# Unread matmuls in every round of a recurrent scan stage, and its last gradient left out

**Trace summary.** The page is one execution under the profiler, slowest core; times in us unless marked ns, Lnnn a source line. Parts: engine busy times, 40 slices in busy tenths (PEclk is TensorE's granted clock), DMA queues, the critical chain, the costliest instruction groups (busy, mean ns, idle before and its releaser), DMA issues. The chain is left out here.

```text
span 1127.6 us, 15143 instructions
## 1 busy us (share of the span) xinstructions
PE 1030.4 (91%) x5736; PEld 797.1 (71%) x5736; DVE 682.4 (61%) x1496; ACT 331.7 (29%) x603; POOL 249.2 (22%) x318
## 2 busy tenths in 40 slices
PE   6899999999999999997899998588999974899997
PEld 5688888888888888886678887344444432787885
DVE  7666666766666666665497776144445454356566
ACT  4334343433334333332342220211112111322220
POOL 2222222222222222220101001413333225111011
PEclk9999999999999999999999999855555556799999
DMA  9300000000000000000300000143322220000000
GB/s 298 103 1 1 2 1 1 1 1 1 1 1 1 1 1 1 2 1 19 125 1 1 1 1 1 39 103 75 76 66 56 65 49 19 1 10 15 15 15 23
DMA packets 32888, 33.59 MB, mean 30 GB/s; under 512 B 6441, under 2 KB 26674, under 8 KB 32818
## 3 DMA queue, kind: packets, MB, share of 16 engines
q1 hardware_dynamic: 32818, 32.64, 10.4%
HBM read 24.24 MB, written 8.39 MB: 29 GB/s over the span
## 5 line engine op out<-in xcount | busy, mean ns | idle before, releaser
L393 POOL TENSOR_TENSOR rope_sum<-rope_cos,rope_sin 128x512 f32<-128x512 f32 x80 | 115.4, 1442 | 258.2 <-DVE rope_sin L514 258.2
L783 PE MATMUL proj<-wo_sb,attn_out_t 128*128 128x256 f32 x512 | 113.2, 379 | 0.7 <-issue 0.7
L429 ACT ACTIVATE rope_exp<-rope_sum 128x512 f32<-128x512 f32 x80 | 50.5, 631 | 207.0 <-POOL rope_sum L393 206.9
L783 PEld LDWEIGHTS proj<-wo_sb,attn_out_t 128*128 128x128 f32 x512 | 96.1, 190 | 13.4 <-issue 0.9
L732 PE MATMUL num<-v_ones,score_masked 128*128 128x129 f32 x512 | 99.4, 276 | 4.7 <-DVE score_masked L572 4.7
L733 PE MATMUL num<-state,q_t 128*128 128x129 f32 x512 | 99.2, 276 | 0.0
L1835 DVE SCALAR_TENSOR_TENSOR m_acc<-m_expert,gates,m_acc 128x256 f32<-128x256 f32 x128 | 61.9, 484 | 48.7 <-PE m_expert L1916 42.2
L732 PEld LDWEIGHTS num<-v_ones,score_masked 128*128 128x128 f32 x512 | 82.2, 191 | 12.9 <-DVE score_masked L572 7.5
L511 DVE TENSOR_TENSOR rope_cos<-proj,cos_sb 128x512 f32<-128x512 f32 x80 | 55.3, 691 | 53.7 <-PE proj L686 53.7
L1404 DVE TENSOR_TENSOR t_w<-g_ps,head_blocks 128x512 f32<-128x512 f32 x64 | 44.3, 691 | 68.6 <-PE g_ps L1594 68.5
L686 PE MATMUL proj<-w_hi,a_h_hi 128*128 128x512 f32 x192 | 79.6, 496 | 3.7 <-DVE w_lo L136 1.9
(11 more groups left out here) (207 smaller groups left out, 1935.0 us busy)
## 6 DMA issues: line engine op xcount, KB each, us to landing
kv_scratch<-t_kv SPq DMA_DIRECT2D x16, 256.0 KB, 2.0
kv_rows<-kv_scratch SPq DMA_DIRECT2D x32, 128.0 KB, 3.5
a_stage<-in_wqkv SPq DMA_DIRECT2D x6, 512.0 KB, 5.5
wo_sb<-in_wo SPq DMA_DIRECT2D x1, 2048.0 KB, 9.8
a_stage<-in_wgu SPq DMA_DIRECT2D x4, 512.0 KB, 9.6
u_scratch<-u_rows SPq DMA_DIRECT2D x32, 64.0 KB, 2.3
t_u<-u_scratch SPq DMA_DIRECT2D x16, 128.0 KB, 2.0
out<-x_sb SPq DMA_DIRECT2D x16, 128.0 KB, 1.7
```

The lines of the kernel that those rows point to most:

```text
L393: pool.tensor_tensor(y[:, parity], t1[:, parity], t2[:, parity], ALU.add).then_inc(s["y_done"], 1)
L783: mm = pe.matmul(proj[:, b, 0:D], o_t[:, i, :], wo[:, i, :], start=(i == 0), stop=(i == H - 1))
```

**Timings so far.**

| what | before |
|---|---|
| median of 3 runs | 1128.33 us (1128.1 to 1129.5) |
| the profiled execution's own time | 1129.69 us |
| its span in the profile | 1127.6 us |
| granted TensorE clock, mean of the span | 0.885 |
| first instruction of the scan stage, first of the expert stage | 713.49 us, 965.30 us |
| first residual, last new weights | 732.82 us, 938.08 us |
| projection of two 128x512 matmuls, near 719 us (clock 1.00) | 0.63 us |
| the same, near 872 us (clock 0.50) | 1.22 us |
| output rows, 128x256 fp32: matmul instructions in attention x512, busy | 113.2 us |
| output rows in the scan stage, 128x256 fp32: x64, busy | 36.9 us |

**Reference program.**

```python
k = (x @ Wk.T).reshape(B, S, H, Dh).transpose(0, 2, 1, 3)
v = (x @ Wv.T).reshape(B, S, H, Dh).transpose(0, 2, 1, 3)
k = k * cos + _rotate_half(k) * sin
...
W0 = jnp.broadcast_to(jnp.eye(Dh, dtype=x.dtype), (B, H, Dh, Dh))
inv_n = 2.0 / (MB * Dh)

def step(W, kv):
    kc, vc = kv
    z = jnp.einsum('bhsd,bhde->bhse', kc, W)
    grad = jnp.einsum('bhsd,bhse->bhde', kc, (z - vc) * inv_n)
    return (W - LR * grad, z)
_, zs = lax.scan(step, W0, (k_c, v_c))
...
out = (out - mu) * lax.rsqrt(var + LN_EPS) * ln_gamma + ln_beta
return out @ Wo.T
```

**Change tried.** Four unread matmuls of 128x512 go in front of the first round, eight behind the last one (once all residuals are done), and two behind the last transposes of the tail. Each round gets one unread 128x128 matmul in `beside_u`, in a part of g_ps that nothing reads, and two in `beside_w`, in a part of z_ps that nothing reads. All are fp32, from 128 rows and with all 128 columns. The gradient of the last round, which no weights are made of, is left out.

```diff
                 norm_turn(1)
 
+                def keep_warm(times):
+
+                    for _ in range(times):
+                        pe.matmul(z_ps[:], ident[:], wo[:].rearrange("p k d -> p (k d)"), start=True, stop=True)
+
+                keep_warm(4)
                 for c in range(NC):
...
                     for n in range(NMB):
                         values(c, n)
                         beside_u(n)
-                        gradient(c, n)
+                        pe.matmul(g_ps[:, 3, P:2 * P], ident[:], blocks[:], start=False, stop=False, skip_group_check=True)
+                        if c * NMB + n + 1 < NC * NMB:
+                            gradient(c, n)
                         beside_w(n)
+                        for i in range(2):
+                            pe.matmul(z_ps[:, P:2 * P], ident[:], blocks[:], start=True, stop=True)
+                pe.wait_ge(u_done, NC * NMB)
+                keep_warm(8)
                 for c in (NC - 2, NC - 1):
                     if c == NC - 1:
                         out_turn(c)
+                        keep_warm(2)
                     for b in range(B):
                         for k in range(KD):
                             out_rows(c, b, k)
```

**Forecast.** The prediction took the rounds as bound by a TensorE-VectorE chain at clock 0.50; 51 us less in rounds and about 5 us in tail and expert stage, together 56 us, gave 1072 us, range 1055 to 1098 us.

**After the run.** Run time went down by 3.6%.

The kernel after takes 1088.94 us (median of 3 runs, 1088.91 to 1090.43) against 1128.33 us before: 39.4 us less, a ratio of 0.9644 with a 95% interval of 0.9627 to 0.9661. The profiled execution has a span of 1088.4 us.

The account below looks back on a forecast made before the run.

Parts of the forecast that it names:

- The few rows of the gradients and the few columns of the values do not hold the clock, dense matmuls do: Scan rounds: matmuls with 16 rows or 32 columns leave the clock at 0.50; dense fp32 ones bring it to 1.00.
- The four unread matmuls ahead of the rounds bring the clock back before the first residual, at little cost: Opening: they run while the first residual waits for its rows, cost little and raise the clock before it.
- At full clock a bare round takes about 1.9 us and a filled one about 2.4 us, 51 us less in all: The 63 rounds: bare ones fall from about 2.7 us; 2.45 us x 63 = 154, from 205.3 us.
- the slots would hold most of the unread matmuls: Each round: slots with 0.41 and 0.81 us idle hold most of the added 0.28 and 0.56 us.
- what values and gradient save: Each round: at full clock values and gradient shrink from 0.66 and 0.81 us to about 0.3 and 0.35.
- The DMA round trip of the next chunk's rows binds in some chunks: Rounds: fetching the next chunk's rows stays as long as before and sets the time in some chunks; no separate size given.
- Tail and expert stage together give 5 us: After the rounds: wide matmuls add some 7 us, tail matmuls halve, expert stage starts at full clock; about 5 us less.
- The last gradient is worth nothing: Last round: leaving out its gradient, which no weights are made of, saves no time.
- The way to the other side that the prediction named: Rounds: clock stays 0.50, added matmuls lie on filled rounds' chain, 64 rounds grow about 1.1 us, 1200 us; slower 0.11.

**Why the prediction was right, and where its sum was off.**

The main cause, shown: the dense unread matmuls inside the rounds (from all 128 rows, with 128 columns) hold TensorE's granted clock at 2.4 GHz (1.00) for most of the rounds, where it had been at 1.2 GHz (0.50); its mean over them went from 0.51 to 0.96. With that the 63 rounds fall from 205.3 to 164.4 us. With the unread matmuls of the rounds taken out and those of the opening and tail kept, the kernel took 1130.55 us against 1130.46 us before. With only those of the rounds it took 1084.56 us. With those of the rounds made from 16 of 128 rows it took 1202.84 us, at a clock of 0.50.

The time of 1088.9 us lies inside the range of 1055 to 1098 us, 17 us above the forecast of 1072 us. Of these 17 us, 10 are the rounds, 5 the tail and the expert stage, and 1.8 the stages ahead of the scan, which the change doesn't touch. The steps, one by one:

- **The few rows of the gradients and the few columns of the values do not hold the clock, dense matmuls do: right for the rows, not tried for the columns, and not enough for the dense ones.** With the unread matmuls of the rounds made from 16 of 128 rows, TensorE was recorded as busy in 273.19 of 274.60 us, at 0.50. But with unread matmuls only in slots without other work the kernel took 1137.65 us at a mean clock of 0.51 in the rounds, although projections and output rows of 128 rows took 2.3 us of each filled round of 3.63 us: some dense work is not enough. The Trainium skill, "TensorE: Matmul & The Clock Gate", Part 1, says that the gate follows how busy the engine has been recently. In these two runs the recorded busy time does not tell the clock, and the measurement decides.
- **The four unread matmuls ahead of the rounds bring the clock back before the first residual, at little cost: right, but of no use.** The opening stayed at 19.3 us, since the first residual waits for its rows from memory, and the clock was back at 729 us, ahead of that residual at 734.6 us. But it fell again at 735.8 us and came back only at 739.2 us. With the opening and tail ones left out, the rounds began at 0.50, raised the clock by themselves at 737.3 us, in the second round, and took 163.2 us.
- **At full clock a bare round takes about 1.9 us and a filled one about 2.4 us, 51 us less in all: too optimistic.** They took 2.15 and 2.77 us, and all rounds became 40.9 us shorter. A filled round is one with projections or output rows beside the chain, a bare one has none. The step that failed in the filled rounds is that the slots would hold most of the unread matmuls. A filled round has no idle time on TensorE, and the unread matmuls of both slots, 0.31 and 0.54 us, lie on the chain. With two more of them a filled round took 3.22 us, with one fewer 2.55 us: 0.22 us for each. A bare round did hold its unread matmuls, with 0.17 us to spare. There the missed term is what values and gradient save: from start to start they went from 0.59 and 0.74 us to 0.36 and 0.43, 0.54 us together, where the prediction took off 0.82 us, from the recorded lengths of 0.66 and 0.81 us, which overlap what follows. The clock also fell once more in the last chunk (0.50 from 882.6 to 892.8 us), which took 26.1 us to its last residual; it took 23.5 us with four unread matmuls beside the weights in place of two, where the clock held.
- **The DMA round trip of the next chunk's rows binds in some chunks: wrong.** After the first residual nothing in the rounds waited for such rows; three waits of VectorE for the residuals' way out to memory cost 2.1 us together.
- **Tail and expert stage together give 5 us: wrong, they gave 0.2.** The eight unread 128x512 matmuls took 7.4 us on the tail's chain, as forecast. But the clock had dropped while TensorE waited 6.36 us for the normalised rows (t_zn) that its next transposes need, so those transposes and the first of the wide ones ran at 0.50. The tail grew by 4.6 us and the expert stage shrank by 4.8 us. With the opening's and the tail's unread matmuls left out, the tail was 27.5 us and the expert stage ran at 1.00 from its start all the same, 157.3 us; so by that trace those of the tail only cost. Why the expert stage had the full clock there is open.
- **The last gradient is worth nothing: nothing speaks against it, and it was not tried alone.** Left out together with the opening and tail matmuls added, it gave a ratio of 1.001 (0.9997 to 1.0023).

The way to the other side that the prediction named, the clock staying at 0.50 and 1200 us, did not come with the change. The kernel whose unread matmuls have 16 rows, held at 0.50, took 1202.84 us, close to it. But no run shows those of 128 rows with the clock at 0.50 throughout: those of 16 rows made a filled round 1.56 us longer (5.19 for 3.63 us), and those of 128 rows made the one filled round that the change's trace has wholly at 0.50, from 886.45 to 891.36 us, 1.28 us longer.

**What to carry to other kernels.**

A latency-bound loop of small matmuls can run at the low clock although TensorE is recorded as busy most of the time (here for 183.2 of 205.3 us), so read the granted clock and not the busy share. Unread matmuls that fill the array can be worth more than they cost, but they are not free in slots that are full: here each one beside the weights cost 0.22 us in a filled round, and leaving them out of the filled slots lost the whole gain. Put them inside the loop that loses the clock, not ahead of it or behind it, and test whether fewer hold the clock, since the step from holding to not holding is worth far more than one matmul. Here one in place of two beside the weights took 1087.3 us, the same as the change.

**What the runs showed of the hardware that was not expected.**

- The low clock costs more than a factor of two in this kernel's own work: one 128x256 fp32 matmul of the output rows took 1.15 us from its start to the start of what follows at 0.50, and 0.53 us at 1.00, a factor of 2.2; the unread pair beside the weights took 1.16 and 0.54 us. The Trainium skill, "TensorE: Matmul & The Clock Gate", Part 1, has the matmul's rate fall by close to two between the clocks, for back-to-back bf16 matmuls.
- Projections and output rows, 128 rows each, did not hold the clock between values and gradients, nor bring it back for some 200 us: with unread matmuls only in the slots without other work, TensorE was busy for 209.90 of 211.90 us at a mean clock of 0.51. Only in the last chunk did the clock rise, at 941.5 us there and at 935.5 us in the kernel before, behind two rounds of output rows and eight 128x128 transposes.
- In the last chunk the clock fell for some 10 us in the change's own trace, although the same unread matmuls ran. Ahead of it TensorE had idled for 0.92 us, waiting for the residual, in a stretch without projections; VectorE had done four statistics instructions of the expert stage first (1.40 us). With the opening and tail matmuls left out, and with one unread matmul beside the weights in place of two, the same wait of 0.92 us was followed by a fall as well (for 7 and 11 us). With four beside the weights the wait was 0.71 us and no fall followed. Whether the wait is the cause was not tried.
